# Silu on ScalarE, token weights stored token by token, and expert weighing in two halves

### What is the reference?

```python
h = silu(einsum('btd,cd->btc', hidden_states, W_up) + b_up)
h = einsum('btc,pc->btp', h, W_down) + b_down
q = einsum('btp,rp->btr', h, W_q).reshape(b, t, 2, 8, 64).transpose(2, 0, 1, 3, 4)
sim = einsum('pbthn,hkpn->pbthk', q, keys)
# top 8 of 45 keys per half and head, then the top 8 of the 64 sums: sc, indices
de = down_embed[indices]
ue = up_embed[indices]
z = einsum('btd,bthkd->bthk', h, de)
z = silu(z * softmax(sc, axis=-1))
out = einsum('bthk,bthkd->btd', z, ue)
```

### What does the change do?

ScalarE computes Silu with the bias in one pass, for the up projection and for the expert weights. A is laid out as token, sequence, column block instead of column block, sequence, token. The weighing runs over tokens 0 to 63 and 64 to 127 apart; the first half, and weighted columns 0 and 1, come before the last gather quarter on VectorE. On ScalarE the exponentials of the group ahead (`wkv1`) go one z step earlier.

```diff
-        A_own = sb("A", [P, NB, PAR, T], F32)
-        A = A_own[:, :, :, :].rearrange("p b r t -> p r b t")
+        A_own = sb("A", [P, T, PAR, NB], F32)
+        A = A_own[:, :, :, :].rearrange("p t r b -> p r b t")
...
 ScalarE, up(g, j):
-                    nc.scalar.activation(hz[:, c, :], ps, ACT.Identity, bias=bup_half[:, c:c + 1], scale=0.5)
-                    last = nc.scalar.activation(h1[:, c, :], ps, ACT.Tanh, bias=bup_half[:, c:c + 1], scale=0.5)
-                last.then_inc(s_act_h, 1)
+                    last = nc.scalar.activation(h1[:, c, :], ps, ACT.Silu, bias=bup[:, c:c + 1])
+                last.then_inc(s_h1, 1)
...
-            def weigh(g):
-                act.wait_ge(s_m, g + 1)
-                nc.scalar.activation(tw[:, :], zs[:, :], ACT.Tanh).then_inc(s_tw, 1)
+            def weigh(g, half_of):
+                c = slice(half_of * T // 2, (half_of + 1) * T // 2)
+                act.wait_ge(s_m, g * 2 + half_of + 1)
+                nc.scalar.activation(wr[:, 0, c], zs[:, c], ACT.Silu).then_inc(s_tw, 1)
...
 ScalarE, one_round:
-                up(mixers, 0)
-                weigh(experts)
-                for n in range(1, 4):
+                weigh(experts, 0)
+                weigh(experts, 1)
+                for n in range(4):
                     up(mixers, n)
...
-                for i in range(5, 7):
+                z_step(mixers, 5)
+                if ahead is not None:
+                    wkv1(ahead)
+                for i in range(6, 8):
                     z_step(mixers, i)
-                if ahead is not None:
-                    wkv1(ahead)
-                z_step(mixers, 7)
...
 VectorE:
-            def up(g, j):
-                dve.wait_ge(s_act_h, g * (CC // 2) + j + 1)
-                c = slice(2 * j, 2 * j + 2)
-
-                nc.vector.scalar_tensor_tensor(h1[:, c, :], h1[:, c, :], 1.0, hz[:, c, :],
-                                               ALU.add, ALU.mult).then_inc(s_h1, 1)
...
+            def weigh1(g, half_of):
+                c = slice(half_of * T // 2, (half_of + 1) * T // 2)
+                dve.wait_ge(s_gsum, g * NQ + half_of * 2 + 2)
+                nc.vector.tensor_tensor(zs[:, c], zs[:, c], pT[:, c], ALU.mult).then_inc(s_m, 1)
+
+            def weigh2(g, half_of):
+                c = slice(half_of * T // 2, (half_of + 1) * T // 2)
+                dve.wait_ge(s_tw, g * 2 + half_of + 1)
+                exp_step(g, nc.vector.tensor_copy(w3[:, 0, c], wr[:, 0, c]))
+                exp_step(g, nc.vector.tensor_tensor(wr[:, 1, c], wr[:, 0, c], w3[:, 0, c], ALU.subtract))
+                exp_step(g, nc.vector.tensor_copy(w3[:, 1, c], wr[:, 1, c]))
+                exp_step(g, nc.vector.tensor_tensor(w3[:, 2, c], wr[:, 1, c], w3[:, 1, c], ALU.subtract))
...
 VectorE, one_round:
                 gather_sum(experts, 1)
+                weigh1(experts, 0)
                 var(mixers, 1)
+                weigh2(experts, 0)
                 gather(experts, 2)
                 gather_sum(experts, 2)
+                wcols(experts, 0)
+                wcols(experts, 1)
                 gather(experts, 3)
                 gather_sum(experts, 3)
-                up(mixers, 0)
-                weigh(experts)
-                up(mixers, 1)
-                up(mixers, 2)
-                wcols(experts, 0)
-                up(mixers, 3)
-                wcols(experts, 1)
+                weigh1(experts, 1)
+                weigh2(experts, 1)
                 best(mixers, 0)
...
 VectorE, last group:
+            for n in range(2):
                 gather(GROUPS - 1, n)
                 gather_sum(GROUPS - 1, n)
-            weigh(GROUPS - 1)
+            weigh1(GROUPS - 1, 0)
+            weigh2(GROUPS - 1, 0)
             wcols(GROUPS - 1, 0)
             wcols(GROUPS - 1, 1)
+            for n in range(2, NQ):
+                gather(GROUPS - 1, n)
+                gather_sum(GROUPS - 1, n)
+            weigh1(GROUPS - 1, 1)
+            weigh2(GROUPS - 1, 1)
             wcols(GROUPS - 1, 2)
```

More of the change, by code:

```diff
@@ L74, in decoder_kernel @@
         bup = sb("bup", [P, CC], F32)
-        bup_half = sb("bup_half", [P, CC], F32)
         wdn = sb("wdn", [P, CC, P], F32)
@@ L118, in decoder_kernel @@
         h1 = scr[:, 0:CC * GT].rearrange("p (c t) -> p c t", c=CC)
-        hz = scr[:, CC * GT:2 * CC * GT].rearrange("p (c t) -> p c t", c=CC)
         hT = sb("hT", [P, GT], F32)
@@ L162, in decoder_kernel @@
         zs = sb("zs", [P, T], F32)
-        tw = sb("tw", [P, T], F32)
         wr = sb("wr", [P, 2, T], F32)
@@ L222, in decoder_kernel @@
         s_up = sem("up_ready")
-        s_act_h = sem("tanh_h_ready")
         s_h1 = sem("h1_ready")
@@ L420, in _ @@
             nc.scalar.activation(w_neg[:, :], decay[:, :], ACT.Exp)
-            nc.scalar.mul(ba_half[:, :], ba[:, :], 0.5)
-            nc.scalar.mul(bup_half[:, :], bup[:, :], 0.5).then_inc(s_neg, 1)
+            nc.scalar.mul(ba_half[:, :], ba[:, :], 0.5).then_inc(s_neg, 1)
             act.wait_ge(s_neg, 1)
@@ L453, in var @@
                 if n == 1:
-                    nc.scalar.activation(warm[:, 0:1], eps[:, 0:1], ACT.Tanh)
+                    nc.scalar.activation(warm[:, 0:1], eps[:, 0:1], ACT.Silu)
             def uk_sum(g):
@@ L587, in one_round @@
                     uk_sum(ahead)
-                for i in range(5, 7):
-                    z_step(mixers, i)
+                z_step(mixers, 5)
                 if ahead is not None:
                     wkv1(ahead)
-                z_step(mixers, 7)
+                for i in range(6, 8):
+                    z_step(mixers, i)
                 slots(mixers)
@@ L628, in _ @@
                 one_round(g, g + 1, g + 2 if g + 2 < GROUPS else None)
-            weigh(GROUPS - 1)
+            weigh(GROUPS - 1, 0)
+            weigh(GROUPS - 1, 1)
             spread(GROUPS - 1, 0)
@@ L668, in _ @@
             wkv_step, wkv_restart = stepper(s_wkv_step, 6)
-            exp_step, exp_restart = stepper(s_exp_step, 8)
+            exp_step, exp_restart = stepper(s_exp_step, 11)
             def flat2(t):
@@ L969, in _ @@
             var(0, 1)
-            for n in range(4):
-                up(0, n)
             best(0, 0)
@@ L991, in _ @@
                 one_round(g, g + 1, g + 2 if g + 2 < GROUPS else None)
-            gather(GROUPS - 1, 0)
-            gather_sum(GROUPS - 1, 0)
-            for n in range(1, NQ):
+            for n in range(2):
                 gather(GROUPS - 1, n)
                 gather_sum(GROUPS - 1, n)
-            weigh(GROUPS - 1)
+            weigh1(GROUPS - 1, 0)
+            weigh2(GROUPS - 1, 0)
             wcols(GROUPS - 1, 0)
             wcols(GROUPS - 1, 1)
+            for n in range(2, NQ):
[3 more added lines that the diff above has]
+            weigh2(GROUPS - 1, 1)
             wcols(GROUPS - 1, 2)
```

### What did one profiled run look like?

The page is one execution under the profiler, slowest core; times in us unless marked ns, Lnnn a source line. Parts: engine busy times, 40 slices in busy tenths (PEclk is TensorE's granted clock), DMA queues, the critical chain, the costliest instruction groups (busy, mean ns, idle before and its releaser), DMA issues.

```text
span 457.7 us, 12825 instructions
## 1 busy us (share of the span) xinstructions
PE 348.2 (76%) x5582; PEld 291.8 (64%) x5592; DVE 299.4 (65%) x949; ACT 198.6 (43%) x357; POOL 38.3 (8%) x38
## 2 busy tenths in 40 slices
PE   2501695764599887996898879968988799894775
PEld 2301473544498666885896768867976688893664
DVE  1297228997954889879637898798368943537101
ACT  1350353692014289770214787712055765302720
POOL 7023000005100000051000000320000000000000
PEclk9855598695557999997569999975599799755999
DMA  8800000019808200189155000892280009909000
GB/s 257 310 0 27 19 2 1 1 69 347 186 4 137 48 3 2 49 335 195 52 99 87 4 1 4 364 157 58 41 147 4 1 15 369 197 4 180 9 1 23
DMA packets 75783, 43.61 MB, mean 95 GB/s; under 512 B 68944, under 2 KB 72528, under 8 KB 73424
## 3 DMA queue, kind: packets, MB, share of 16 engines
q1 hardware_dynamic: 74672, 41.21, 35.3%
q0 software_dynamic: 480, 1.57, 1.1%
q10 hardware_dynamic: 576, 0.01, 0.1%
HBM read 24.83 MB, written 1.18 MB: 57 GB/s over the span
## 4 chain that ended last, share of the span: by engine, by line
PE 51%; DVE 25%; ACT 14%; issue 6%; DMA 3%; SPq 0%; DVEq 0%; ACTq 0%
PE bank L1012 35%; PE bank L1183 9%; ACT A L547 5%; PE bank L1164 4%; DVE oh_row L849 3%; DVE scr L748 3%; DVE bb L741 2%; DVE wcol L883 2%; ACT scr L482 2%; DMA wa<-attn_WT 1%; ACT scr L483 1%; DMA oh_row<-a_scratch 1%; PE bank L1102 1%; DVE scr L757 1%; DVE rstd L683 1%
## 5 line engine op out<-in xcount | busy, mean ns | idle before, releaser
L1012 PEld LDWEIGHTS bank<-Z,oh_row 128*64 128x64 bf16 x3072 | 79.7, 149 | 17.8 <-issue 17.8
L1012 PE MATMUL bank<-Z,oh_row 128*64 128x16 bf16 x3072 | 81.5, 204 | 11.7 <-issue 7.8
L514 ACT CAST Z<-bank 128x512 bf16<-128x512 f32 x96 | 50.5, 596 | 23.4 <-PE bank L1012 18.3
L1183 PE MATMUL bank<-ue,A 128*128 128x256 f32 x256 | 59.3, 379 | 0.2
L1183 PEld LDWEIGHTS bank<-ue,A 128*128 128x128 f32 x256 | 48.3, 190 | 8.3
L1012 PE MATMUL bank<-y,mean_w 128*128 128x256 f32 x32 | 13.3, 556 | 38.7 <-DVE y L751 31.2
L547 ACT COPY A<-bank 128x512 f32<-128x512 f32 x32 | 35.3, 1104 | 11.1 <-PE bank L1164 11.1
L1012 PE MATMUL bank<-aa,wup 128*128 128x256 f32 x128 | 37.4, 463 | 3.2 <-DVE aa L685 3.2
L1012 PE MATMUL bank<-hT,deT 128*128 128x256 f32 x128 | 36.4, 410 | 2.7 <-ACT Z L514 2.6
L1012 PEld LDWEIGHTS bank<-aa,wup 128*128 128x128 f32 x128 | 30.2, 239 | 9.6 <-issue 3.9
L883 DVE TENSOR_TENSOR wcol<-oh_col,w 64x1536 bf16<-64x1536 bf16 x32 | 30.4, 950 | 7.5 <-PE bank L1012 7.3
(11 more groups left out here) (135 smaller groups left out, 540.5 us busy)
## 6 DMA issues: line engine op xcount, KB each, us to landing
oh_row<-a_scratch SPq DMA_DIRECT2D x16, 1024.0 KB, 7.5
ue<-up_embed SPq DMA_DIRECT2D x1, 2048.0 KB, 10.6
wup<-W_upT SPq DMA_DIRECT2D x1, 1024.0 KB, 8.8
deT<-down_embed_T SPq DMA_DIRECT2D x1, 1024.0 KB, 6.7
out<-AT SPq DMA_DIRECT2D x4, 256.0 KB, 3.3
xT<-xT_in POOLq DMA_DIRECT2D x3, 256.0 KB, 4.0
vT<-ctxT_in POOLq DMA_DIRECT2D x3, 256.0 KB, 3.8
wa<-attn_WT SPq DMA_DIRECT2D x1, 512.0 KB, 6.7
```

The source lines that it names most:

```text
L514: nc.scalar.copy(Z3[:, part, 2 * n:2 * n + 2, :].rearrange("p b t -> p (b t)"), ps_ring[n % 4][:, :]).then_inc(s_zpart[part], 1)
L1012: return nc.tensor.matmul(out_, lhsT, rhs, start=start, stop=stop)
L1183: last = nc.tensor.matmul(ps_out[r][:, 0:D], A[:, r, b, :], ue[:, b, :], start=False, stop=b == NB - 1, skip_group_check=True)
```

### What were the times without the change?

| | us |
|---|---|
| median of 3 runs | 463.93 (463.69 to 464.58) |
| the profiled execution's own time | 459.82 |
| its span | 457.7 |
| TensorE matmul busy | 348.2 (76%) |
| VectorE busy | 299.4 (65%) |
| ScalarE busy | 198.6 (43%) |
| share of the chain that ended last | PE 51%, DVE 25%, ACT 14%, issue 6%, DMA 3% |

### What was predicted before the run?

Bound by chains hopping between engines, not one busy engine; 8.4 + 5 + 4 + 6 = 23.4 us saved gives 440.5, put at 442 for the gather's half clock and VectorE's new order; range 436 to 452.

### Faster or slower?

New time over old: 0.9666, so faster.

The changed kernel takes 449.12 us (median of 4 runs, 447.96 to 450.75) against 464.25 us of the kernel before (463.69 to 466.92) in the same comparison: ratio 0.9666, 95% interval 0.9617 to 0.9714. The profiled executions differ by less, 449.17 against 459.82 us, spans 447.0 against 457.7 us: over all comparisons of this study the kernel before took between 458.0 and 466.9 us, and its profiled execution is one of the quicker. What follows explains the 10.7 us between the two traces; the other 4.4 us of the 15.1 between the medians lie in the spread of the kernel before and stay open.

What follows compares the result with a forecast made beforehand.

Steps and rivals of the forecast that it cites:

- four terms: Savings forecast: up projection 8.4 us, mixer exponentials 5, token weights 4, end 6.
- Both terms: End: earlier columns and faster turn copies save 6 us; mixers: exponentials one z step earlier save 5 us in two rounds.
- "8.4 us" for Silu in the up projection: Up projection: Silu written straight to h1 leaves about 0.8 us after the last up matmul, saving 2.8 us in three rounds.
- 4 us for faster copies of the token weights in the rounds: Copy into A falls from 1104 to 600 ns; half of 32 copies hide, saving 1.3 us a round, 4 in all.
- The way to the slower side: Output matmuls: A's strided weight load takes 305 ns against 190, showing in all 256: 29 us, for 470 us; slower 0.06.

### Why was the prediction right in direction and range, and where its sum failed?

The forecast was 442 us, 436 to 452, and faster; the kernel takes 449.12. The sum of four terms was 23.4 us; the medians show 15.1 and the two traces, which the following goes by, 10.7. That the time fell within the range owes much to the width of the range: two of the four terms held, two did not.

**Main cause of the outcome: two waits that the change took away, at the end and before the gather.** At the end, TensorE used to stand idle 6.04 us from the last gather to the first weighted column; with the first two columns made during the gather it stands 1.10 us, and the stage from the last gather to the output matmuls fell from 25.43 to 18.62 us. With the columns made late again (and all else as changed) the stage took 22.61 us and the kernel 451.6, in runs from 449.4 to 454.2. In the two rounds with a group ahead, VectorE used to wait 2.70 us for an exponential; with that issued one z step earlier, gather to up projection fell from 57.74 to 51.89 us in sum, and with the exponential late again it took 57.64 and the kernel 451.03, in runs from 449.0 to 455.0. With these two parts kept, and the store layout, VectorE's order in the rounds and the up projection's Silu all put back, the kernel took 451.48 us beside 460.3 of the kernel before. In the traces the two are 12.7 us of the 10.7; all other stages together give back 2.0. Both terms were rightly predicted: 6 and 5 us, measured 6.8 and 5.9. Of the 6.8, 4.0 came from the columns; the faster copies gave 1.7 where they alone were undone, and the last 1.1 was not separated.

**The failed step: "8.4 us" for Silu in the up projection.** It was read as the gap from the last up matmul (242.90 us) to the last down matmuls (246.53 us), less 0.8. But TensorE had worked in that gap: 12 down matmuls, 2.75 us, that are there in every run. The row itself said what could be won, an idle of 1.04 us (1.35 and 0.68 in the other rounds). The row between (timeline before, second round):

```profile
242.74 2.75 PE L1012 MATMUL bank<-scr,wdn 128*128 128x256 f32 x12
```

And Silu was not needed to win that idle. In the kernel before, VectorE put a weighted column between two products (timeline before, first round):

```profile
149.08 1.91 DVE L883 TENSOR_TENSOR wcol<-oh_col,w 64x1536 bf16<-64x1536 bf16 x2
...
151.03 0.69 DVE L757 SCALAR_TENSOR_TENSOR scr<-scr 128x512 f32<-128x512 f32 x1
...
151.78 1.13 PE L1012 MATMUL bank<-scr,wdn 128*128 128x256 f32 x4 [1.35 <-DVE scr L757]
```

With Identity, Tanh and product put back and the columns left in their new place, the kernel took 446.87 us and the three up stages 38.72 us (39.19 with Silu, 42.01 before). With the columns put back between the products as well, 449.56 us and 42.06. So with Tanh kept, moving the columns removes the wait, and Silu, with the columns moved, buys nothing that shows. Whether Silu alone, in the old order, would remove the wait was not run. The stages gained 2.8 us: 3.9 behind the last up matmul, less 1.0 by which the up matmuls themselves took longer, at another granted clock. The term was 5.6 us too large.

**The second failed step: 4 us for faster copies of the token weights in the rounds.** The copy did fall to 595 ns, as said. (The 1.3 us a round had no working that gives it: eight copies a round, 0.5 us shorter each, are 4 us, and the half that was said to show is 2.) The stage from the down projection's result (hT) to the output took 85.24 us in the three rounds, against 84.82 before. Against the run with the old layout put back alone it was the same in round one, 2.0 us longer in round two and 0.9 us shorter in round three. In the first two, VectorE's chain of top-k, scan and mean decides when the seventh spread may start, so the time went into TensorE's idle before the mean of the group ahead, 1.80 us in round two, where the kernel before has 0.13. Behind it in round two the granted clock fell from 1.00 to 0.50, that is from the upper to the lower of its two levels (2.4 and 1.2 GHz), and eight matmuls of the mean's square and z took 3.78 us that took 2.02 in the kernel before. With the old layout the clock stayed at 1.00 there and the kernel took 448.25 us: in sum the layout neither gains nor costs what can be measured. The fall does not follow from the idle alone: five traces have the new layout and this idle in both rounds, and in only two of the ten places did the stage take about 2 us longer. The Trainium skill, "TensorE: Matmul & The Clock Gate", section "What's actually happening", calls the lower clock the default and says that activity releases it; the trace agrees in this place, where the clock fell behind an idle that the other layout does not have, though with the up projection's Tanh and the old order put back it stayed at 1.00 behind 1.79 us of the same idle in round two.

**The way to the slower side, named and doubted, was half right.** It said that the strided weight load of A would rise to 305 ns and show in full, 29 us. The load rose to 307 ns, and the 29 us did not come; but the output stage pays 0.57 us a round and 0.54 at the end, 2.2 us, which the sum had at zero. The old layout's rounds take 22.33 us there, as before, the new one's 22.90. The Trainium skill, "SBUF — State Buffer", section "Door 1: The DMA port swizzle", says that each access that goes on to a new 16-byte line of SBUF pays a penalty; the load agrees in direction (307 against 190 ns), and the matmuls show 0.57 us of it.

So of the 12.7 us between 23.4 and 10.7, the up projection makes 5.6, the token weights 4.4 (4 forecast, 0.4 lost), the weight loads 2.2, and the start (+1.1) and the last gather (+1.1) another 2.2; the end and the exponentials, both better than forecast by 0.8 and 0.9, take 1.7 of it back. The causes of the start and the last gather were not sought.

### What carries over to other kernels?

A gap between two pieces of an engine's work is not a wait: take from it what the engine itself still has to do there, and read the idle that the profile prints in front of the late row. Then ask which instruction on the releasing engine came just before; if it is another stage's work, moving it may be the whole gain, as it was here even with Tanh kept. A faster step upstream of another engine's chain turned into idle of TensorE here, and in some rounds the clock fell behind that idle.

### What did the runs show of the hardware?

- Weights read at a stride of 128 bytes loaded in 307 ns instead of 190, and almost all of it hid: groups of eight output matmuls, 1.73 us in the chain before, took 1.78. The store that filled them fell from 1104 to 595 ns in exchange.
- A TensorE idle of 1.80 us, after a stretch at full clock, was followed by half clock for over 6 us in the changed kernel (0.59, 0.50, 0.50 in three windows from 261.2 to 272.2 us); with the up projection's Identity, Tanh and product put back, the same place was granted 0.59 for 4.0 us and then 0.98, and the stage took no longer than before (29.53 us). The cost of the same idle differed from run to run.
- Once the columns were early, the end met the transposes of row one-hots: issued at 408.06 us, they let the seventh spread start at 421.40, after 0.64 us of TensorE idle.
- The runs of one kernel scattered over 1 to 6 us (451.2 to 452.2, 444.0 to 448.0, 449.0 to 455.0), while stages such as output to gather agreed within 0.02 us a round between kernels of one layout.
